# Layer 0 of a four-layer kernel on eight cores: head transposes ahead of a layer-2 projection, weight scale and two quantising passes moved up

## The chip, the cores and the metric

The kernel runs on all 8 cores of one Trainium2 chip, cores 0 to 3 on one die and 4 to 7 on the other. Each core takes one of the eight sequences of the batch and computes it from start to end; the cores exchange nothing. The metric is device microseconds of the slowest core, as the median of several runs. A core has TensorE (PE, with PEld for its weight loads), VectorE (DVE), ScalarE (ACT), GpSimd (POOL) and SyncE (SP), which issues the DMAs. The engines run their own instruction lists in order and meet at semaphores.

## The reference

The model has four layers, 0 to 3. Each adds to x (8 sequences of 128 rows, 256 wide) an attention to a context and then a feed-forward part, both weighted by the tanh of a gate. Layer 0 and the context side of layer 2 bear on the change.

The attention of layer 0 goes over the core's own context of 128 rows with 32 heads of width 8: the projections of queries, keys and values, an RMS norm of each head's queries and keys, softmax of the scaled scores, the weighted values, and x plus the gated result.

The feed-forward part of layer 0 has quantised weights. Its input is normed, rotated by a Hadamard matrix of 256, and rounded to 8-bit steps per row. A weight matrix is divided by the mean of its absolute values, rounded, and clipped to -1, 0 and 1:

```python
scale = jnp.clip(jnp.mean(jnp.abs(w)), EPS)
q = jnp.clip(jnp.round(w / scale), -1.0, 1.0) * scale
```

Gate and up are 256 to 1024; silu(gate) times up is rotated by a Hadamard matrix of 1024, rounded per row, and multiplied by the quantised down matrix.

Layer 1 follows with an attention of many projections and wide weights (C in the kernel) and a feed-forward part (D). The attention of layer 2 (E) takes its keys and values from the contexts of all eight sequences, 1024 rows. Its keys and values do not depend on x, so the kernel projects, rounds and transposes them while the first layers run.

## The kernel before, in words

`program` writes one list of instructions per engine and part: A_tensor, A_scalar, A_gpsimd and A_vector for the attention of layer 0, then B_ for its feed-forward part, C_ to H_ for the rest, joined in that order at the bottom. Nothing is planned at run time: the order of an engine's list is the order of its work, and flags (semaphores) order it against the other engines. SyncE issues all DMAs from one list of names (line 2090): x, the own context, the weights of A, gates, the other contexts, E_bias, E_kv (the key and value weights of layer 2), B_gate, B_up, B_down, the Hadamard matrices, and the weights of C.

**The attention, A.** TensorE projects keys, queries and values. ScalarE squares, VectorE sums the squares per head and finds the inverse roots by three Newton steps, then writes the normed heads K and Q (normed_heads, line 399). `turn` (line 298) transposes them on TensorE, 8 blocks each; ScalarE copies one half of each (line 348), VectorE the other (line 407). Then come the scores in two halves of 16 heads (line 322, four operand groups, 32 instructions each), four exponentials per half on ScalarE (line 364), the PV pass of each half (line 331), VectorE's copy of each half (line 422), TensorE's transposes of it (line 338, four per half), and VectorE's division by the sums and the addition to X (lines 428, 429, 229).

**Layer-2 keys and values on the side.** The eight contexts are done in rounds r of two. `E_project(pe, r, halves)` (line 1440) multiplies two contexts by the key half (0, bank 7) or the value half (1, bank 6) of E_kv in eight matmuls, and `E_add_bias` (line 1450) adds the bias in two more. `E_keys` on VectorE takes the maximum per head, the step and its inverse, divides (line 1541), and rounds (line 1544). POOL multiplies by the step (E_scaled_keys, line 1510), and the product is split into three bf16 parts: E_high and E_middle on ScalarE, E_rest_of_high and E_low on POOL. `E_turn_keys` transposes the parts on TensorE, `E_keys_T` copies them out on ScalarE. `E_values_read` (line 1553) copies the values out. A later round waits for the bank of the one before.

In the kernel before, round 0's key projection stands in A_tensor ahead of `turn`, without its bias; the bias and the value projection stand between the two score halves.

**The feed-forward part, B.** `B_weight_sums` (line 479) sums the absolute values of gate, up or down over 2048 columns on VectorE; `B_weight_total` (line 486) adds the partitions with a matrix of ones on TensorE, gate and up together (group 0, in a bank that TOTALS names), down alone (group 1); `B_weight_scale` (lines 491, 492) makes scale and inverse. `B_magic` (line 496) on ScalarE multiplies a weight by the inverse and adds 1.5 * 2^23, which rounds it; `B_unmagic` (line 500) takes the constant off again into bf16; `B_clamp` (line 504) on VectorE clips to -1 and 1. The first is called the first weight pass here, the second the second pass. In B_tensor, X is transposed (`turn_x`, line 221), copied by ScalarE (`x_T`), and rotated (line 242 with had256); `quantise` on VectorE (from line 597) rounds the rows; TensorE transposes them (line 515), ScalarE copies (line 559), and gate and up are multiplied, with the value projection of round 1 between them. `C_prepare` on VectorE prepares small factors for C while the rotation runs. VectorE multiplies silu and up (line 630) and does three butterfly steps of the second rotation; TensorE does the rest of it with had128 (lines 530, 535).

**Order before around the change.** VectorE in A_vector: copies of the turned heads, sum of gate, E_keys of round 0, sum of up, copies of the two PV halves, scale, output. TensorE: second PV pass, total, output transposes. ScalarE: exponentials of the first half, value copy of round 0, exponentials of the second half, E_high, first pass of gate; in B_scalar, after X: second pass of gate, E_middle, first pass of up, copy of the quantised rows, second pass of up. VectorE in B_vector: clamp of gate, E_keys of round 1, clamp of up. The total of group 0 lay in bank 7, and so waited for E_keys of round 0 to have read the keys there.

Of the kernel before, what the change touches and what calls it, by code (L numbers as in the profile page):

```python
# [85 lines left out]
def program(nc, t, out):  # L86
    with ExitStack() as ctx:
# [198 lines left out]
        def A_tensor(pe):  # L286
# [20 lines left out]
            E_project(pe, 0, (0,), bias=False)  # L307
# [6 lines left out]
            for half in range(2):  # L314
                if half:
                    E_add_bias(pe, 0)
                    E_project(pe, 0, (1,))
                    pe.wait_ge(A_exp.sem, A_exp.at(3))
                for m in range(4):
                    for j in range(4):  # L320
                        rows_ = slice(32 * j, 32 * j + DA)
                        last = nc.tensor.matmul(PS[:, j, m * P:(m + 1) * P], A_T[K_][rows_, 4 * half + m, :],
                                                A_T[Q_][rows_, 4 * half + m, :], start=True, stop=True)
                        if m == 3:
                            last.then_inc(A_scores.sem, 1)
# [8 lines left out]
            B_weight_total(pe, 0)  # L334
            for half in range(2):
                pe.wait_ge(A_oTs.sem, A_oTs.at(half))
                for m in range(4):
                    last = nc.tensor.transpose(PS[:, A_OUT + half, m * P:(m + 1) * P], A_oT[:, half, m, :], ident[:])
                last.then_inc(A_o.sem, 1)

        def A_scalar(act, ch):
# [18 lines left out]
            for r in range(8):  # L360
                if r == 4:
                    E_values_read(act, 0)
                act.wait_ge(A_scores.sem, A_scores.at(r))
                nc.scalar.activation(A_p[:, r // 4, r % 4], PS[:, r % 4, :], ACT.Exp, scale=DA ** -0.5).then_inc(A_exp.sem, 1)
            E_high(act, 0)
            B_magic(act, ch, 0)
# [7 lines left out]
        def A_vector(dve, ch):  # L374
# [43 lines left out]
            E_keys(dve, ch, 0)  # L418
            B_weight_sums(dve, ch, 1)
            for half in range(2):  # L420
                dve.wait_ge(A_pv.sem, A_pv.at(half))
                nc.vector.tensor_copy(flat(A_oT[:, half]), PS[:, A_PV + half, :]).then_inc(A_oTs.sem, 1)
            B_weight_scale(dve, ch, 0)
# [33 lines left out]
        B_scaled = flag("B_scaled", 2)  # L457
        TOTALS = ((7, 0, 2), (5, 2, 3))
# [22 lines left out]
        def B_weight_total(pe, group_):  # L481
            bank, first, end = TOTALS[group_]
            pe.wait_ge(B_summed.sem, B_summed.at(end - 1))
            if group_ == 0:
                pe.wait_ge(E_kread.sem, E_kread.at(0))
# [67 lines left out]
        def B_scalar(act, ch):  # L553
            x_T(act, LB, X_B)
            B_unmagic(act, ch, 0)
            E_middle(act, 0)
            B_magic(act, ch, 1)
            act.wait_ge(B_qturned.sem, B_qturned.at(0))
            nc.scalar.copy(flat(B_qT), PS[:, X_B, 0:P].bitcast(BF16)).then_inc(B_qTs.sem, 1)  # L559
            B_unmagic(act, ch, 1)  # L560
# [30 lines left out]
        def B_vector(dve, ch):  # L591
# [30 lines left out]
            B_clamp(dve, 0)  # L622
            E_keys(dve, ch, 1)
            B_clamp(dve, 1)
# [1657 lines left out]
```

## Time and profile before

| what | value |
|---|---|
| time, median of 3 runs | 265.81 us (264.77 to 270.04) |
| profiled execution, its own time | 264.29 us |
| its span on the slowest core (core 4) | 262.5 us |
| spans of the eight cores | 256.7 to 262.5 us |
| busy on core 4: PE, DVE, ACT, POOL | 207.2, 180.5, 135.9, 93.6 us |
| chain of waits by engine | PE 37%, DVE 31%, ACT 13%, issue 8%, DMA 4%, POOL 4% |

The time of a run is that of the slowest core with what lies around its span. The profiled execution is one run, so sums made with its durations are sums against 264.29 us. Busy shares are averages over eight parts with different limits; the change touches about the first quarter of the span, so the timeline and the chain of waits of that stretch say more than the shares. The span of a matmul group is from the start of its first to the modelled end of its last instruction. The granted clock of TensorE (PEclk) is given as a share of full speed.

### The profile page before, as it was taken

The numbers are of one execution on the slowest core, as the hardware profiler recorded it, in microseconds if no ns is written. First come the engines' busy times: TensorE is split into PE (matmuls) and PEld (weight loads), VectorE is DVE, ScalarE is ACT, GpSimd is POOL, SyncE is SP. The second block draws the span as 40 slices with busy tenths as digits, with TensorE's granted clock in tenths as the row PEclk, the third lists the DMA queues.
The fourth block names the chain that finished last, engine by engine and source line by source line (L and its number), as shares of the span: only waits on it lengthen the run. The fifth ranks groups of instructions, "written<-read, shape, count | busy, mean of one in ns | idle before, by whom it ended". The sixth has DMA issues, their size and how long they took to land.

```text
span 262.5 us, 4063 instructions; the slowest of 8 cores (256.7 to 262.5 us)
## 1 busy us (share of the span) xinstructions
PE 207.2 (79%) x1401; PEld 153.0 (58%) x1408; DVE 180.5 (69%) x482; ACT 135.9 (52%) x309; POOL 93.6 (36%) x137
## 2 busy tenths in 40 slices
PE   0868577978985999798899899795467767997595
PEld 0557354845633556567677789683134445683494
DVE  5329788987999979999897417134799993655022
ACT  1205688376245687766430319420588994444430
POOL 5060141304444544555351690301277780101100
PEclk9979979799998699999999899979797997999889
DMA  5997995004440389999700598000000000000000
GB/s 132 284 353 262 351 330 206 2 0 165 171 80 2 65 290 350 282 294 318 221 0 0 137 308 281 4 0 0 0 2 0 4 1 2 0 0 0 2 0 20
DMA packets 11893, 32.27 MB, mean 123 GB/s; under 512 B 6217, under 2 KB 7890, under 8 KB 9570
## 3 DMA queue, kind: packets, MB, share of 16 engines
q1 hardware_dynamic: 11874, 32.02, 38.6%
q8 instruction: 11, 0.18, 0.3%
q14 instruction: 8, 0.07, 0.1%
HBM read 30.84 MB, written 0.13 MB: 118 GB/s over the span
## 4 chain that ended last, share of the span: by engine, by line
PE 37%; DVE 31%; ACT 13%; issue 8%; DMA 4%; POOL 4%; SPq 2%; POOLq 0%; DVEq 0%; ACTq 0%
PE PS L242 16%; DMA E_kv<-in_E_kv 4%; PE PS L1440 3%; DVE small L1757 3%; DVE C_stats L735 3%; ACT front L1296 2%; DVE front L749 2%; PE PS L1272 2%; ACT front L1708 2%; SPq L2090 2%; PE PS L912 2%; DVE X L1886 2%; DVE front L1764 1%; DVE front L1100 1%; DVE front L1098 1%
## 5 line engine op out<-in xcount | busy, mean ns | idle before, releaser
L242 PE MATMUL PS<-back,front 128*128 128x512 f32 x48 | 23.9, 633 | 0.0
L1440 PE MATMUL PS<-E_kv,ctxT 128*128 128x256 f32 x64 | 18.6, 442 | 3.8 <-DMA E_kv<-in_E_kv 3.0
L1708 ACT ACTIVATE front<-PS,small 128x1024 f32<-128x1024 f32 x16 | 19.3, 1207 | 3.7 <-POOL small L1724 3.6
L1757 DVE TENSOR_REDUCE small<-PS 128x1 f32<-128x1024 f32 x16 | 19.4, 1222 | 2.3 <-PE PS L1647 2.2
L975 ACT ACTIVATE front<-PS,C_top 128x128 f32<-128x128 f32 x32 | 11.3, 368 | 13.0 <-DVE C_top L1081 13.0
L1440 PEld LDWEIGHTS PS<-E_kv,ctxT 128*128 128x128 f32 x64 | 13.7, 221 | 6.9 <-issue 4.6
L743 POOL TENSOR_TENSOR C_rstd<-C_rstd,minus_half 128x4 f32<-128x4 f32 x12 | 12.4, 1030 | 12.1 <-DVE C_rstd L740 12.1
L950 ACT ACTIVATE front<-PS,C_offset,C_rstd 128x128 f32<-128x128 f32 x32 | 12.2, 483 | 7.0 <-POOL C_offset L1013 7.0
L242 PE MATMUL PS<-front,back 128*128 128x128 f32 (+1 forms) x103 | 14.8, 306 | 1.3 <-ACT back L559 0.7
L912 PE MATMUL PS<-back,front 128*128 128x256 f32 x64 | 15.3, 382 | 0.2 <-POOL front L1034 0.2
L1724 POOL TENSOR_SCALAR small<-small,ln 128x1 f32<-128x1 f32 x16 | 9.8, 612 | 14.0 <-DVE small L1757 13.7
L242 PEld LDWEIGHTS PS<-front,back 128*128 128x128 f32 (+1 forms) x104 | 13.2, 206 | 2.2 <-issue 0.7
L242 PEld LDWEIGHTS PS<-back,front 128*128 128x128 f32 x48 | 9.1, 202 | 8.3 <-issue 8.0
L242 PEld LDWEIGHTS PS<-E_vq,front 128*128 128x128 bf16 x128 | 4.4, 97 | 15.2 <-ACT front L1702 13.1
L226 ACT COPY xT<-PS 128x256 f32<-128x256 f32 x5 | 1.9, 372 | 21.6 <-PE PS L221 21.6
L912 PEld LDWEIGHTS PS<-back,front 128*128 128x128 f32 x64 | 11.6, 190 | 2.3 <-POOL front L1034 0.6
L1647 PE MATMUL PS<-E_kT,front 128*128 128x512 bf16 x27 | 9.9, 455 | 3.6 <-ACT front L1696 1.7
L1764 DVE TENSOR_SCALAR front<-front 128x1024 bf16<-128x1024 f32 x16 | 11.4, 722 | 1.5 <-ACT front L1708 1.5
L242 PE MATMUL PS<-E_vq,front 128*128 128x16 bf16 x128 | 5.8, 171 | 8.3 <-ACT front L1702 8.3
L735 DVE BATCH_NORM_STATS2 C_stats<-PS 128x6 f32<-128x128 f32 x48 | 10.6, 284 | 1.0 <-PE PS L242 0.9
L1025 POOL TENSOR_TENSOR front<-front,C_sum 128x512 f32<-128x512 f32 x8 | 8.4, 1048 | 7.4 <-DVE C_sum L1089 7.4
L1034 POOL TENSOR_TENSOR front<-front 128x512 f32<-128x512 f32 x7 | 8.1, 1156 | 7.5 <-DVE front L749 7.5
(364 smaller groups left out, 559.1 us busy)
## 6 DMA issues: line engine op xcount, KB each, us to landing
back<-in_C_proj SPq DMA_DIRECT2D x1, 4096.0 KB, 15.7
back<-in_C_qx SPq DMA_DIRECT2D x1, 2048.0 KB, 25.3
back<-in_C_q SPq DMA_DIRECT2D x1, 2048.0 KB, 7.6
back<-in_F_w SPq DMA_DIRECT2D x2, 1024.0 KB
front<-in_B_gate SPq DMA_DIRECT2D x1, 1024.0 KB, 12.1
front<-in_B_up SPq DMA_DIRECT2D x1, 1024.0 KB, 14.2
front<-in_B_down SPq DMA_DIRECT2D x1, 1024.0 KB, 16.8
back<-in_C_kx SPq DMA_DIRECT2D x1, 1024.0 KB, 18.4
```

The source lines that it names most:

```text
L242: last = nc.tensor.matmul(dst, a, b, start=n == 0, stop=n == len(pairs) - 1)
L735: ch.mark(nc.vector.bn_stats(C_stats[:, n, h, :], PS[:, bank, h * P:(h + 1) * P]))
L743: return nc.gpsimd.tensor_tensor(C_rstd[:, n, :], C_rstd[:, n, :], minus_half[:, 0:4], ALU.pow)
L912: last = nc.tensor.matmul(PS[:, OUT_BANK, 0:D], C_[u % 2]["cat"][:, h, :], wC["proj"][:, 4 * block_of(u) + h, :], start=u == 0 and h == 0, ...
L950: last = nc.scalar.activation(C_[u % 2]["qn"][:, h, :], PS[:, Q_BANK[u % 2], h * P:(h + 1) * P], ACT.Identity, scale=C_rstd[:, 1 + u % 2, ...
L975: last = nc.scalar.activation(C_[u % 2]["p"][:, h, :], PS[:, S_BANK, h * P:(h + 1) * P], ACT.Exp, bias=C_top[:, u % 2, h:h + 1], accum_out ...
L1440: nc.tensor.matmul(PS[:, bank, b * D:(b + 1) * D], ctxT[:, 2 * r + b, k, :], wE_kv[:, k, half * D:(half + 1) * D], start=k == 0 and b == 0 ...
L1647: last = nc.tensor.matmul(PS[:, E_SCORES[u % 3] + n, :], E_qT[:, u % 2, u // 2, :], E_kT[:, u // 2, n * 512:(n + 1) * 512], start=True, st ...
L1708: nc.scalar.activation(E_e[:, u % 2], two(E_SCORES[u % 3]), ACT.Exp, scale=small[:, u:u + 1], bias=small[:, 48 + u:49 + u], accum_out=smal ...
L1724: nc.gpsimd.tensor_scalar(small[:, 48 + u:49 + u], small[:, 80 + u:81 + u], small[:, 32 + u:33 + u], ln_255[:], ALU.mult, ALU.add).then_in ...
L1757: nc.vector.tensor_reduce(small[:, 80 + u:81 + u], two(E_SCORES[u % 3]), AX.X, ALU.max).then_inc(E_top.sem, 1)
L1764: nc.vector.tensor_scalar(E_pb[:, u % 2], E_e[:, u % 2], MAGIC, MAGIC - 1.0, ALU.add, ALU.subtract).then_inc(E_pbs.sem, 1)
```

## The change

On TensorE the key projection of round 0 moves from ahead of `turn` to between the two score halves, bias included, and the value projection of round 0 moves from there to the end of A_tensor, behind the output transposes, with a wait for the scale (its bank 6 now holds the total). The total of gate and up moves from behind the second PV pass to between the two PV passes, and its wait for the key read goes. On VectorE the sum of up comes directly after that of gate, then the scale, and E_keys of round 0 stands between the copies of the two PV halves. On ScalarE both first passes come at the end of A_scalar, ahead of E_high; the value copy of round 0 moves behind the second pass of gate, and the second pass of up ahead of the copy of the quantised rows. In B_vector both clamps stand ahead of E_keys of round 1. No DMA is added, removed or moved, and POOL's list stays as it was.

```diff
--- before.py
+++ after.py
@@ -304,7 +304,6 @@
             matmuls(PS[:, A_BANK[Q_], 0:D], [(xT[:, k, :], wA_q[:, k, :]) for k in range(KC)]).then_inc(A_projected.sem, 1)
             loaded(pe, "A_v")
             matmuls(PS[:, A_V, 0:D], [(ctxT[:, 0, k, :], wA_kv[:, k, D:2 * D]) for k in range(KC)]).then_inc(A_values.sem, 1)
-            E_project(pe, 0, (0,), bias=False)
             pe.wait_ge(A_vs.sem, A_vs.at())
             turn(K_)
             turn(Q_)
@@ -313,8 +312,7 @@
             pe.wait_ge(A_T_dve.sem, A_T_dve.at(Q_))
             for half in range(2):
                 if half:
-                    E_add_bias(pe, 0)
-                    E_project(pe, 0, (1,))
+                    E_project(pe, 0, (0,))
                     pe.wait_ge(A_exp.sem, A_exp.at(3))
                 for m in range(4):
                     for j in range(4):
@@ -331,12 +329,15 @@
                         last = nc.tensor.matmul(PS[32 * j:32 * j + 32, A_PV + half, m * P:(m + 1) * P], A_v1[:, 4 * half + m + TA * j, :],
                                                 A_p[:, half, j, m * P:(m + 1) * P], start=True, stop=True)
                 last.then_inc(A_pv.sem, 1)
-            B_weight_total(pe, 0)
+                if half == 0:
+                    B_weight_total(pe, 0)
             for half in range(2):
                 pe.wait_ge(A_oTs.sem, A_oTs.at(half))
                 for m in range(4):
                     last = nc.tensor.transpose(PS[:, A_OUT + half, m * P:(m + 1) * P], A_oT[:, half, m, :], ident[:])
                 last.then_inc(A_o.sem, 1)
+            pe.wait_ge(B_scaled.sem, B_scaled.at(0))
+            E_project(pe, 0, (1,))
 
         def A_scalar(act, ch):
             def squares(n):
@@ -358,12 +359,11 @@
             nc.scalar.activation(gates[:], gates[:], ACT.Tanh).then_inc(gates_ready.sem, 1)
             turned(Q_)
             for r in range(8):
-                if r == 4:
-                    E_values_read(act, 0)
                 act.wait_ge(A_scores.sem, A_scores.at(r))
                 nc.scalar.activation(A_p[:, r // 4, r % 4], PS[:, r % 4, :], ACT.Exp, scale=DA ** -0.5).then_inc(A_exp.sem, 1)
+            B_magic(act, ch, 0)
+            B_magic(act, ch, 1)
             E_high(act, 0)
-            B_magic(act, ch, 0)
 
         def A_gpsimd(pool, ch):
             norm_power(pool, ch, LA)
@@ -415,12 +415,13 @@
             turned(K_)
             turned(Q_)
             B_weight_sums(dve, ch, 0)
-            E_keys(dve, ch, 0)
             B_weight_sums(dve, ch, 1)
+            B_weight_scale(dve, ch, 0)
             for half in range(2):
                 dve.wait_ge(A_pv.sem, A_pv.at(half))
                 nc.vector.tensor_copy(flat(A_oT[:, half]), PS[:, A_PV + half, :]).then_inc(A_oTs.sem, 1)
-            B_weight_scale(dve, ch, 0)
+                if half == 0:
+                    E_keys(dve, ch, 0)
             dve.wait_ge(gates_ready.sem, gates_ready.at())
             dve.wait_ge(A_o.sem, A_o.at(1))
             o = PS[:, A_OUT:A_OUT + 2, :].rearrange("p half (m j d) -> p j (half m) d", m=4, j=4)
@@ -455,7 +456,7 @@
         B_summed = flag("B_summed_F_diff", 3)
         B_total = flag("B_total_H_down", 2)
         B_scaled = flag("B_scaled", 2)
-        TOTALS = ((7, 0, 2), (5, 2, 3))
+        TOTALS = ((6, 0, 2), (5, 2, 3))
         B_whole = flag("B_whole_H_yTs", 3)
         B_quantised = flag("B_quantised", 3)
         B_rotated = flag("B_rotated_G_scores")
@@ -481,8 +482,6 @@
         def B_weight_total(pe, group_):
             bank, first, end = TOTALS[group_]
             pe.wait_ge(B_summed.sem, B_summed.at(end - 1))
-            if group_ == 0:
-                pe.wait_ge(E_kread.sem, E_kread.at(0))
             nc.tensor.matmul(PS[:, bank, first:end], ones[:], B_abs[:, first:end], start=True, stop=True).then_inc(B_total.sem, 1)
 
         def B_weight_scale(dve, ch, group_):
@@ -553,11 +552,11 @@
         def B_scalar(act, ch):
             x_T(act, LB, X_B)
             B_unmagic(act, ch, 0)
+            E_values_read(act, 0)
             E_middle(act, 0)
-            B_magic(act, ch, 1)
+            B_unmagic(act, ch, 1)
             act.wait_ge(B_qturned.sem, B_qturned.at(0))
             nc.scalar.copy(flat(B_qT), PS[:, X_B, 0:P].bitcast(BF16)).then_inc(B_qTs.sem, 1)
-            B_unmagic(act, ch, 1)
             nc.scalar.activation(unread_silu[:], eps5[:], ACT.Silu)
             for n in range(2):
                 act.wait_ge(B_gate.sem, B_gate.at(n))
@@ -620,8 +619,8 @@
 
             quantise([(PS[:, ROT_B, 1:D], lambda: dve.wait_ge(B_rotated.sem, B_rotated.at()))], B_h[:, 1:D], B_q[:, 1:D], rstd[:], 0, scales_x)
             B_clamp(dve, 0)
+            B_clamp(dve, 1)
             E_keys(dve, ch, 1)
-            B_clamp(dve, 1)
 
             for n in range(2):
                 c = slice(n * 512, (n + 1) * 512)
```

## Rows read from the trace of the kernel before

**Rows 1.** Spans and mean granted clock of two of the eight cores.

```profile
core 0: 262.2 us, clock 0.928
...
core 4: 262.5 us, clock 0.928
```

**Rows 2.** Timeline, core 4, first 32 us: start, us, engine, line, operation [idle before <-releaser].

```profile
14.41 0.76 DVE L399 TENSOR_TENSOR back<-PS,back 128x256 f32<-128x256 f32 x2
...
15.13 3.44 PE L1440 MATMUL PS<-E_kv,ctxT 128*128 128x256 f32 x8 [3.03 <-DMA E_kv<-in_E_kv]
...
21.18 2.27 DVE L479 TENSOR_REDUCE B_abs<-front 128x1 f32<-128x2048 f32 x1
...
22.57 2.06 ACT L364 ACTIVATE back<-PS 128x512 f32<-128x512 f32 x4 [1.85 <-PE PS L322]
...
22.74 1.89 PE L1440 MATMUL PS<-E_kv,ctxT 128*128 128x256 f32 x8
23.37 0.68 DVE L1525 TENSOR_REDUCE E_steps<-PS 128x32 f32<-128x512 f32 x1
...
25.41 0.43 DVE L1544 TENSOR_SCALAR back<-back 128x512 f32<-128x512 f32 x1
...
28.09 1.08 PE L331 MATMUL PS<-back 128*32 128x128 f32 x32 [1.12 <-ACT back L364]
...
29.24 0.69 DVE L422 COPY back<-PS 128x512 f32<-128x512 f32 x1 [0.60 <-PE PS L331]
29.34 1.30 PE L338 MATMUL PS<-ident,back 128*128 128x128 f32 x8
...
31.60 0.48 DVE L229 SCALAR_TENSOR_TENSOR X<-back,gates,X 128x256 f32<-128x256 f32 x1
```

**Rows 3.** Chain of waits, core 4: start us, us, what.

```profile
18.58 1.97 PE PS L298 x16
...
45.64 3.23 PE PS L1440 x8
```

**Rows 4.** Timeline, core 4, 32 to 53 us.

```profile
32.14 0.44 PE L221 MATMUL PS<-ident,X 128*128 128x128 f32 x2 [1.50 <-DVE X L229]
...
32.88 2.00 ACT L500 ACTIVATE front<-front,magic 128x2048 bf16<-128x2048 f32 x1
...
33.13 2.04 PE L242 MATMUL PS<-had,xT 128*128 128x256 f32 x4 [0.55 <-ACT xT L226]
...
34.84 0.62 ACT L1474 CAST back<-back 128x512 bf16<-128x512 f32 x1
...
35.69 0.42 DVE L597 TENSOR_REDUCE small<-PS 128x1 f32<-128x255 f32 x1 [0.53 <-PE PS L242]
...
38.27 0.37 ACT L559 COPY back<-PS 128x256 bf16<-128x256 bf16 x1 [0.82 <-PE PS L515]
...
41.77 1.04 PE L242 MATMUL PS<-front,back 128*128 128x512 bf16 x4
...
42.67 0.75 DVE L630 SCALAR_TENSOR_TENSOR back<-PS,small,back 128x512 f32<-128x512 f32 x1 [0.95 <-ACT back L564]
...
52.89 0.16 DVE L491 TENSOR_SCALAR B_wscale<-PS 128x1 f32<-128x1 f32 x1 [0.77 <-PE PS L486]
```

**Rows 5.** Windows of core 0: stretch, length, busy us of each engine, PEclk, DMA share, GB/s.

```profile
19.75:21.50 1.75, 1.75 (x10) 1.74 (x9) 0.00 (x0) 0.65 (x2) 0.00 (x0) 0.50 1.02 337
```

**Rows 6.** DMA issues, core 4: KB, us from issue to landing.

```profile
front<-in_B_gate SPq DMA_DIRECT2D x1, 1024.0 KB, 12.1
front<-in_B_up SPq DMA_DIRECT2D x1, 1024.0 KB, 14.2
```

**Rows 7.** Timeline, core 4, SyncE's issues of the two weights.

```profile
5.89 0.67 SPq L2090 DMA_DIRECT2D front<-in_B_gate  x1
...
6.59 0.71 SPq L2090 DMA_DIRECT2D front<-in_B_up  x1
```

**Rows 8.** Windows of core 4.

```profile
33.20:35.20 2.00, 2.00 (x5) 1.64 (x6) 1.92 (x9) 2.00 (x2) 1.60 (x2) 0.50 1.10 369
```

**Rows 9.** Timeline, core 2, 17 us.

```profile
17.82 3.75 PE L1440 MATMUL PS<-E_kv,ctxT 128*128 128x256 f32 x8 [5.72 <-DMA E_kv<-in_E_kv]
```

## The prediction

> **What bounds the kernel now.** I read the spans of the cores first [rows 1]: core 4 ends last, so its trace carries the sum; the profiled execution took 264.29 us around its span of 262.5. Everything the change touches lies in the first 62 us, so next I read the start of the timeline [rows 2]. The heads of layer 0 are normed at 15.17 (14.41 + 0.76), but TensorE, which has sat idle for 3.03 us, is held until 15.13 by the landing of E_kv, for a layer-2 key projection that stands in front of the head transposes. It takes 3.44 us; the same eight matmuls take 1.89 further down. The transposes then take 1.97, from 18.58 to 20.55 [rows 3]. VectorE, ScalarE and TensorE hand on to each other until the second PV pass at 28.09 [rows 2]; VectorE copies its result at 29.24 to 29.93, and X is written at 32.08.
>
> From there to 42.67 the order is: X transposed on TensorE, the Hadamard rotation, quantising on VectorE, the quantised rows copied by ScalarE at 38.27, gate, a layer-2 projection, up, and the first product [rows 4]. Much later one wait is left that this change can reach: VectorE idles 0.77 us before 52.89, waiting for TensorE [rows 4], which had run a key projection at 45.64 in 3.23 us [rows 3].
>
> **The change, part by part.** *Heads first.* Normed K is ready at about 14.8, so the transposes begin near 14.9 instead of 18.58. Their price depends on the clock. Hot they took 1.97; on core 0, at a granted clock of 0.50 (1.2 of 2.4 GHz), about 10 ran in 1.75 us [rows 5], so 16 cost 2.8 and, with the shared ends, up to 3.4. The 3.03 us idle is still ahead of them, so I take 3.2, near the cold end: they end at 18.1, 2.4 earlier; with the two prices as ends, 2.2 to 3.7 earlier. The Trainium skill, "TensorE: Matmul & The Clock Gate" (What's actually happening), says that TensorE is throttled by default and that activity releases it, which speaks against this move: the projection paid for the warming, and the transposes come to pay. By that rule they cost 1.2 to 1.4 more than 1.97 and without it nothing more; the trace agrees, with 0.50 on core 0.
>
> *What follows.* Q is copied by 18.85 instead of 21.26. From there to the second PV pass the chain keeps its length: the key projection now stands between the two score passes, where the value projection stood, and ran there in 1.89 beside four exponentials of 2.06 [rows 2]. So the second PV pass would run at 25.7 to 26.75, 2.4 earlier. ScalarE's copy of the values leaves this stretch too, which is worth nothing, as the scores were awaited there.
>
> *VectorE then becomes the bound.* The two weight sums, 2.27 each, run from 18.9 to 23.5. Their data is there: gate was issued at 5.89 and up at 6.59 [rows 7], and they landed 12.1 and 14.2 later [rows 6], at 18.0 and 20.8. On TensorE the total now waits for both sums; queued behind that wait is the second PV pass, but the total comes after the first PV pass, near 24.6, so it waits for nothing and ends at 24.9. VectorE waits for it: scale (two small instructions, 0.35 with gaps) to 25.35, copy of the first half (0.69) to 26.05, the key steps E_keys from 23.37 to 25.84 in the old trace [rows 2], 2.47, to 28.55, copy of the second half to 29.25. Before, that copy ended at 29.93. Of 2.4 us, 0.7 is left: the PV result stands for 1.8 us behind E_keys. That is what is late next.
>
> *X and the value projection.* From that copy to X took 2.15 (29.93 to 32.08); so X at 31.4. But TensorE now has the whole value projection of layer 2 ahead of X's transposes. It starts at about 29.95, behind the output transposes, and costs about 2.05 hot with its bias (1.89 and a small rest) and 3.7 cold: 32.0 or 33.65, against 32.14. Its added wait for the scale costs nothing: that is done at 25.35. I take the hot value: the engine goes straight on from the transposes. So 0.6 of the 0.7 is given back, and X's transposes are 0.1 earlier.
>
> *ScalarE.* Both first passes (taken as long as the second ones, 2.0 to 2.1 each) now run between 25.4 and 29.8, beside E_keys and the output; E_high behind them is needed only after X. One pass less after X, but both second passes now stand ahead of the copy of the quantised rows: from X's transposes 0.74 to the first [rows 4], then 2.00, the value copy (0.6, an estimate from the 0.62 of the cast beside it), the cast 0.62, 2.00 and gaps: 6.1, so 38.15, against 38.27. The rotation ran at a clock of 0.50 from 33.13 to 35.17 [rows 4, 8]; straight after the value projection it could run in about 1.0. That is hidden: VectorE idled 0.53 before 35.69 for it, and ScalarE is later than VectorE in any case. No DMA is moved, and POOL's order stays.
>
> *Clamps first.* The second clamp needs ScalarE's second pass and holds E_keys behind it until about 38.9; E_keys then ends near 41.6. Up is still released by TensorE's own queue (gate, then the projection): 41.77 becomes 41.65, and the first half of up is done at 42.2. The first product had waited until 42.67 for SiLU [rows 4]; ScalarE is free of the second pass by then, so SiLU comes earlier. Gain 0.45.
>
> *Later.* With SiLU earlier, TensorE's next bursts move closer together, so the key projection that took 3.23 [rows 3] may run in 1.89; VectorE recovers at most its 0.77. I take 0.6, bounds 0 and 0.77. The bank of the total (6 for 7) and the wait for the key read that it drops cost nothing either way: its result is read long before the value projection overwrites it.
>
> Sum on core 4: 0.45 + 0.6 = 1.05, so 264.29 becomes 263.2. Other cores gain more: on core 2 the first projection began at 17.82 [rows 9], 2.7 later than on core 4, and that wait goes too; but the slowest core gives the time. The runs shown have a median of 265.81, 1.5 above the profiled one, and a lowest of 264.77; for that I add 0.4: **263.6**.
>
> **Rivals.** *Slower: the value projection runs cold.* TensorE sat idle 1.12 us before 28.09 and 1.50 before 32.14 [rows 2, 4], and at 33.20 the clock was 0.50 [rows 8]. In the new order it idles some 2 us between the transposes of the first and the second output half, as E_keys holds the copy. If the clock falls there, the projection costs 3.7, X is turned at 33.65, and all behind it is 1.6 later than in my sum; only the later 0.6 stays. It decides as soon as X's transposes start after 32.6. Time: 264.29 + 1.2 - 0.6 = 264.9, with 0.4 for the runs 265.3; with the clock falling again in the rotation and later, up to 266.5. The Trainium skill's page "TensorE: Matmul & The Clock Gate" (What's actually happening), by which inactivity throttles, would have it so. The gap of 1.12 us was followed by no lower clock: the second PV pass took as long as the passes at full clock need, 1.08. A gap of 2 lies beyond both that were seen, hence a good share of the chance. Chance 0.25.
>
> *Faster: late landings set the runs.* Where the slowest core is one like core 2, 2.7 us later at E_kv, it gains 2 to 2.5 rather than 1: 261.5 to 262.5. For it: core 0, at 262.2 close behind [rows 1], was still at its transposes at 21.5 [rows 5], when core 4 had ended them at 20.55. Against it: in this execution core 4 was slowest. Chance 0.18.
>
> *Nothing arrives.* The sums are the bound if up lands late, say 2 us: the total then stands before the second PV pass, VectorE's chain slips as much, and X comes where it came: 264.3 to 265.3. Chance 0.10. The forecast keeps 0.47.
>
> **How the numbers follow.** 263.6 is the forecast's time. The range 261.2 to 266.4 takes in the faster case, the empty one and nearly all of the cold one. About 2% (5.3 us) is what a measurement of this kernel can tell from no change; no case reaches that. For what the traces don't show of the other 200 us I leave 0.07 faster and 0.05 slower.
>
> **What would show it.** Right: transposes at 14.9 with no DMA named ahead; VectorE never idle for PV half 1 but the PV result waiting for E_keys; X's transposes released by TensorE's own projection, not by X; up released by TensorE's queue. Wrong: a granted clock of 0.50 in the value projection; X's transposes away from 32.0 by over 0.5; the total released by a DMA; a first product that still waits for SiLU.

## The result: slower by 1 to 2%, with TensorE at its lower clock in layer 0

The changed kernel has a median of 269.43 us (269.13 to 272.42, five runs). Its ratio to the kernel before is 1.023, interval 1.0172 to 1.0288. The same kernel compared once more gave 269.05 us and 1.0107, interval 1.0041 to 1.0174. So it is slower, on one side or the other of 2%; 263.6 was forecast, and 269.43 lies above the range. (The ratios leave out executions in which a die was disturbed or that ran over 1.5% above the kernel's fastest, while the medians count all, so that the kernel before, with a median of 269.71 over the five runs beside these, is the faster one all the same.)

The profiled execution took 269.13 us. First the cores of the changed kernel: span in us, mean granted clock.

```profile
core 0: 259.0 us, clock 0.941
core 1: 267.3 us, clock 0.898
...
core 6: 265.7 us, clock 0.910
core 7: 265.9 us, clock 0.910
```

Before, the spans lay between 256.7 and 262.5 [rows 1]. Core 0 is now 3.2 us shorter than it was then, core 1 4.8 us longer than the slowest core before. The span follows the clock: 8.3 us between cores 0 and 1 over 0.043. Where core 1 lost its clock is in its timeline (start, duration, engine, line, operation, in brackets the idle time before it and what ended it).

```profile
14.84 3.65 PE L298 MATMUL PS<-ident,back 128*128 128x128 f32 x16 [3.72 <-DVE back L399]
...
19.36 2.09 PE L320 MATMUL PS<-back 8*128 8x128 f32 x32 [0.88 <-DVE back L407]
...
21.38 3.78 PE L1439 MATMUL PS<-E_kv,ctxT 128*128 128x256 f32 x8
...
25.52 2.09 PE L320 MATMUL PS<-back 8*128 8x128 f32 x32
...
27.54 1.94 PE L329 MATMUL PS<-back 128*32 128x128 f32 x32
...
29.93 1.93 PE L329 MATMUL PS<-back 128*32 128x128 f32 x32
30.03 0.16 DVE L490 TENSOR_SCALAR B_wscale<-PS 128x2 f32<-128x2 f32 x1 [4.83 <-PE PS L485]
...
34.93 3.06 PE L1439 MATMUL PS<-E_kv,ctxT 128*128 128x256 f32 x8
...
38.05 0.38 PE L221 MATMUL PS<-ident,X 128*128 128x128 f32 x2
...
47.48 0.75 DVE L629 SCALAR_TENSOR_TENSOR back<-PS,small,back 128x512 f32<-128x512 f32 x1
```

Read it from the top. The head transposes start at 14.84, released by VectorE's norm and no longer by a transfer, and cost 3.65. Then every block of TensorE up to the second PV pass takes 1.8 to 1.9 times what it takes on core 0 below. VectorE idles 4.83 us ahead of the scale, because TensorE reaches the total late. The second PV pass starts at 29.93 instead of 28.09 [rows 2], X is transposed at 38.05 instead of 32.14 and the first product is at 47.48 instead of 42.67 [rows 4]. That last difference is 4.8 us, which is also the difference of the slowest spans, 267.3 to 262.5. The windows of core 1 show why (stretch, length, busy us of PE, PEld, DVE, ACT and POOL, granted clock, DMA share, GB/s).

```profile
10.00:13.00 3.00, 1.12 (x5) 0.64 (x4) 1.94 (x9) 0.76 (x2) 0.00 (x0) 1.00 1.01 200
...
22.00:26.00 4.00, 4.00 (x18) 2.78 (x20) 2.29 (x1) 1.50 (x4) 0.00 (x0) 0.50 1.03 338
26.00:30.00 4.00, 4.00 (x70) 3.28 (x70) 0.00 (x0) 2.06 (x4) 0.00 (x0) 0.50 0.99 328
```

The granted clock stood at 1.00 (2.4 GHz) up to 13 us and fell while TensorE waited 3.72 us for the norm. It is 0.50 (1.2 GHz) through both later stretches, with TensorE the only engine without a pause, and is back at 1.00 only at about 37.5. Core 0 shows the same code at the upper level.

```profile
14.98 3.50 PE L298 MATMUL PS<-ident,back 128*128 128x128 f32 x16 [2.99 <-DVE back L399]
...
19.36 1.17 PE L320 MATMUL PS<-back 8*128 8x128 f32 x32 [0.87 <-DVE back L407]
...
20.46 1.99 PE L1439 MATMUL PS<-E_kv,ctxT 128*128 128x256 f32 x8
...
25.95 1.08 PE L329 MATMUL PS<-back 128*32 128x128 f32 x32 [0.81 <-ACT back L363]
...
28.08 0.43 DVE L1543 TENSOR_SCALAR back<-back 128x512 f32<-128x512 f32 x1
28.43 0.68 DVE L422 COPY back<-PS 128x512 f32<-128x512 f32 x1
...
29.66 1.89 PE L1439 MATMUL PS<-E_kv,ctxT 128*128 128x256 f32 x8
...
31.61 0.38 PE L221 MATMUL PS<-ident,X 128*128 128x128 f32 x2
...
37.18 0.37 ACT L559 COPY back<-PS 128x256 bf16<-128x256 bf16 x1
...
41.26 0.74 DVE L629 SCALAR_TENSOR_TENSOR back<-PS,small,back 128x512 f32<-128x512 f32 x1
...
41.49 1.06 POOL L1509 TENSOR_TENSOR back<-back,E_steps 128x512 f32<-128x512 f32 x1 [3.08 <-DVE back L1543]
...
42.04 0.79 DVE L634 TENSOR_TENSOR back<-back 128x256 f32<-128x256 f32 x1
...
43.16 1.96 PE L1439 MATMUL PS<-E_kv,ctxT 128*128 128x256 f32 x8 [0.75 <-ACT E_kT L1478]
```

Here only the transposes are slow; the clock is back at 19.0, ahead of the scores. Between these two cores lie the others: in layer 0 the clock is at 0.50 from about 14 us (16 on core 2) to 24.5 on cores 3 and 4, to 26.5 on core 2, and to 31 on cores 6 and 7, where it falls once more from 34 to 38. On core 5 it falls late, from 26 to 33.

The steps of layer 0, as means over the eight cores of each profiled execution, worked out from the starts in the timelines: the first score pass (S1); from there to the second PV pass (PV2); to X; to X's transposes; to the first product; to the X of the feed-forward block (XB); and the latest XB of a core. "After 2" is the second execution of the changed kernel.

| kernel | S1 | S1 to PV2 | to X | to X's transposes | to product | to XB | latest XB |
|---|---|---|---|---|---|---|---|
| before | 22.21 | 6.68 | 3.51 | 0.54 | 10.60 | 17.81 | 63.73 |
| after | 19.20 | 9.18 | 5.46 | 1.50 | 9.54 | 18.39 | 66.68 |
| after 2 (e9) | 18.91 | 8.24 | 5.16 | 0.95 | 9.60 | 18.16 | 65.05 |
| e1 | 22.66 | 6.98 | 5.72 | 1.61 | 9.51 | 18.34 | 68.11 |
| e2 | 17.73 | 6.95 | 5.44 | 1.33 | 9.56 | 18.30 | 61.35 |
| e3 | 18.85 | 8.82 | 5.16 | 0.54 | 12.89 | 17.73 | 68.12 |
| e4 | 19.30 | 9.83 | 3.51 | 0.54 | 10.94 | 17.73 | 63.68 |
| e5 | 21.19 | 6.70 | 3.85 | 0.54 | 10.65 | 17.73 | 64.04 |
| e6 | 17.79 | 7.08 | 4.63 | 1.47 | 9.45 | 17.85 | 60.40 |
| e7 | 17.81 | 7.07 | 6.12 | 0.82 | 9.64 | 18.38 | 63.13 |
| e8 | 17.84 | 7.21 | 5.53 | 0.54 | 13.03 | 17.73 | 64.11 |
| e10 | 17.72 | 8.50 | 3.51 | 0.54 | 10.96 | 17.73 | 59.56 |
| e11 | 17.96 | 8.34 | 3.78 | 0.83 | 9.43 | 18.09 | 61.31 |
| e12 | 22.19 | 6.68 | 4.83 | 0.54 | 10.95 | 17.75 | 64.82 |

The change brings the first scores 3.0 to 3.3 us forward and gives back 1.6 to 2.5 on the way to the second PV pass and 1.6 to 2.0 on the way from there to X. Not all of that is the clock: on core 0, at the upper level, the way from the second PV pass to X takes 4.83 where it took 3.51, and X's transposes 0.3 longer than before to follow.

### The profile page after: what moved, and what is told of

It is laid out like the page before. It is cut to its first block, busy times and chain, and to the rows that moved or that the text cites. A ratio compares the mean times of both kernels' runs of the same rounds, so it can differ in the third digit from the quotient of the medians.

```text
span 267.3 us, 4069 instructions; the slowest of 8 cores (259.0 to 267.3 us)
## 1 busy us (share of the span) xinstructions
PE 213.2 (80%) x1408; PEld 156.4 (58%) x1408; DVE 181.3 (68%) x482; ACT 136.3 (51%) x309; POOL 93.7 (35%) x137
## 4 chain that ended last, share of the span: by engine, by line
PE 39%; DVE 38%; ACT 11%; issue 6%; POOL 4%; POOLq 0%; DVEq 0%; ACTq 0%
PE PS L242 16%; DVE small L1756 4%; PE PS L1439 3%; DVE C_stats L734 2%; ACT front L1295 2%; PE PS L2005 2%; DVE front L748 2%; DVE front L1763 2%; PE PS L1271 2%; PE PS L320 2%; PE PS L911 1%; DVE X L1885 1%; ACT front L499 1%; DVE front L1099 1%; DVE front L1097 1%
## 5 line engine op out<-in xcount | busy, mean ns | idle before, releaser
L242 PE MATMUL PS<-back,front 128*128 128x512 f32 x48 | 23.1, 615 | 0.0
L974 ACT ACTIVATE front<-PS,C_top 128x128 f32<-128x128 f32 x32 | 11.3, 366 | 12.9 <-DVE C_top L1080 12.8
L1646 PE MATMUL PS<-E_kT,front 128*128 128x512 bf16 x32 | 11.4, 457 | 2.8 <-ACT front L1707 1.4
```

The costliest lines, as they stand in the source:

```text
L242: last = nc.tensor.matmul(dst, a, b, start=n == 0, stop=n == len(pairs) - 1)
L974: last = nc.scalar.activation(C_[u % 2]["p"][:, h, :], PS[:, S_BANK, h * P:(h + 1) * P], ACT.Exp, bias=C_top[:, u % 2, h:h + 1], accum_out ...
L1646: last = nc.tensor.matmul(PS[:, E_SCORES[u % 3] + n, :], E_qT[:, u % 2, u // 2, :], E_kT[:, u // 2, n * 512:(n + 1) * 512], start=True, st ...
```

## The experiments

**CLOCK**: the early key projection, taken from the front, had brought TensorE back to its upper level; without it the blocks behind run at 0.50. On core 4 before, the first stretch here is the projection, the second the scores:

```profile
15.50:18.50 3.00, 3.00 (x9) 2.27 (x8) 0.00 (x0) 0.00 (x0) 2.77 (x4) 0.50 0.98 330
19.00:22.00 3.00, 2.13 (x35) 1.92 (x36) 2.12 (x3) 1.28 (x3) 0.61 (x1) 1.00 0.93 329
```

**ORDER**: the new order costs by itself, whatever the clock: E_keys between the two PV copies, the value projection ahead of X's transposes.

**e1: the key projection back ahead of the heads, all else new.**

```
+            E_project(pe, 0, (0,), bias=False)
             pe.wait_ge(A_vs.sem, A_vs.at())
...
-                    E_project(pe, 0, (0,))
+                    E_add_bias(pe, 0)
```

> The changed kernel with one part undone: the key projection of round 0 stands ahead of the head transposes again, and only its bias stays between the score halves. Theory CLOCK (what was lost is TensorE's clock: with no projection ahead of the transposes it stays at 0.50 through transposes, scores and PV on most cores): the clock is back at 1.00 before the scores on every core as in the kernel before, X's transposes lie between 29 and 35 us on all cores instead of up to 38, and the ratio to the kernel before is 0.985 to 1.000. Rival ORDER (the value projection ahead of X's transposes and both second passes ahead of the copy of the quantised rows cost the time on every core): nothing of that is undone here, so the ratio stays at 1.01 to 1.03.

Measured: 1.0199 (1.0114 to 1.0284), 271.33 us. As slow as the change; CLOCK in its simple form missed. The timeline of core 6:

```profile
18.29 3.75 PE L1440 MATMUL PS<-E_kv,ctxT 128*128 128x256 f32 x8 [7.57 <-DMA E_kv<-in_E_kv]
...
28.38 1.17 PE L321 MATMUL PS<-back 8*128 8x128 f32 x32 [1.78 <-ACT back L364]
29.49 1.84 PE L330 MATMUL PS<-back 128*32 128x128 f32 x32
...
36.35 3.50 PE L1440 MATMUL PS<-E_kv,ctxT 128*128 128x256 f32 x8
```

The wait for E_kv is back, and ahead of the scores the theory holds: on all eight cores the clock is at 1.00 again before the first of them, as in the kernel before, where after the change it was so on two. But only the bias stands between the score passes now: TensorE idles 1.78 us there, its next PV pass takes 1.84 instead of 1.08, and the value projection 3.50. On all eight cores the clock falls a second time between 22.5 and 30 us. The fall has moved, not gone.

**e2: the changed kernel, with six matmuls of 256 columns that nothing reads, in TensorE's idle time ahead of the heads.**

```
             matmuls(PS[:, A_V, 0:D], ...).then_inc(A_values.sem, 1)
+            for _ in range(6):
+                nc.tensor.matmul(PS[:, 7, 0:D], ident[:], wA_q[:, 0, :], start=True, stop=True)
             pe.wait_ge(A_vs.sem, A_vs.at())
```

> The changed kernel with six matmuls of 128x256 added on TensorE between the value projection of layer 0 and the head transposes, into an unused bank; nothing reads their result. At half clock they take about 2.6 us and end before the heads are normed. CLOCK: stretches at 0.50 in the first 40 us become shorter on most cores, transposes still begin near 14.9, X's transposes come at 31 to 34 on most cores, ratio 0.98 to 1.00. ORDER: six more matmuls change nothing or cost, ratio 1.01 to 1.03.

Measured: 0.9943 (0.9885 to 1.0001), 264.83 us. No instruction of the changed kernel is moved, yet the slowdown is gone. Core 1 again, windows and then timeline:

```profile
12.00:14.00 2.00, 1.66 (x8) 1.13 (x6) 1.73 (x9) 0.00 (x0) 0.00 (x0) 1.00 0.91 196
...
22.00:26.00 4.00, 2.53 (x71) 1.98 (x68) 3.32 (x5) 2.74 (x5) 0.00 (x0) 1.00 0.97 294
```

```profile
17.60 1.17 PE L322 MATMUL PS<-back 8*128 8x128 f32 x32 [0.88 <-DVE back L409]
...
18.71 1.99 PE L1441 MATMUL PS<-E_kv,ctxT 128*128 128x256 f32 x8
...
24.82 1.08 PE L331 MATMUL PS<-back 128*32 128x128 f32 x32
...
31.36 0.38 PE L221 MATMUL PS<-ident,X 128*128 128x128 f32 x2
```

Clock 1.00 ahead of the heads and in the stretch that stood at 0.50, scores 1.17 for 2.09, X's transposes 31.36 for 38.05. The transposes of the heads took 1.94 and the scores 1.17 on all eight cores. ORDER can't explain this; CLOCK does. On cores 3, 5 and 7 it still falls to 0.50, from 26 us or later to 33, where TensorE waits for the second copy (the 1.33 in the table).

**e3: the value projection behind the rotation instead of ahead of X's transposes.**

```
-            pe.wait_ge(B_scaled.sem, B_scaled.at(0))
-            E_project(pe, 0, (1,))
...
+            pe.wait_ge(B_scaled.sem, B_scaled.at(0))      # in B_tensor, behind the rotation
+            E_project(pe, 0, (1,))
```

> The changed kernel with the value projection of round 0 moved from ahead of X's transposes to behind the Hadamard rotation; all else as changed. ORDER: X's transposes follow X at once, 0.6 us earlier on a core whose clock is full and up to 3 us on one at 0.50, and the ratio falls to 1.00 or below. CLOCK: the stretch at 0.50 in layer 0 stays, the rotation runs at 0.50 again in more cores, and the ratio stays at 1.01 to 1.03.

Measured: 1.0128 (1.0023 to 1.0232), 270.74 us. X's transposes follow X at once (0.54), but the first product comes 12.9 us behind them instead of 9.5: ScalarE's copy of the values, which stands ahead of the copy of the quantised rows with a cast and a weight pass between, now waits 3.01 us for this projection. In the timeline of core 0 that copy starts at 39.80; it was at 37.18 after the change, behind a transpose 0.5 later than this one.

```profile
31.14 0.44 PE L221 MATMUL PS<-ident,X 128*128 128x128 f32 x2 [1.50 <-DVE X L229]
36.90 0.58 ACT L1552 COPY E_v<-PS 128x512 f32<-128x512 f32 x1 [3.01 <-PE PS L1449]
...
39.80 0.36 ACT L559 COPY back<-PS 128x256 bf16<-128x256 bf16 x1
```

**e4: the kernel before, with the key projection alone moved between the score passes.**

```
-            E_project(pe, 0, (0,), bias=False)
...
-                    E_add_bias(pe, 0)
+                    E_project(pe, 0, (0,))
                     E_project(pe, 0, (1,))
```

> The kernel before with one part alone: the key projection of round 0 moved from ahead of the head transposes to between the score halves, with its bias, in front of the value projection that stands there. CLOCK: the stretch at 0.50 from about 14 us lasts past 24 us on several cores, ratio 1.01 to 1.03 though nothing else is changed. ORDER: the E_kv wait and 3.4 us of projection leave the front, about 2 us come back between the score halves, ratio 0.99 to 1.00.

Measured: 1.0128 (1.0035 to 1.0221), 269.48 us. "Heads first" alone is enough to lose. Core 1:

```profile
19.40 2.09 PE L321 MATMUL PS<-back 8*128 8x128 f32 x32 [0.88 <-DVE back L406]
21.41 3.78 PE L1439 MATMUL PS<-E_kv,ctxT 128*128 128x256 f32 x8
```

These are the prices of core 1 above, with VectorE's and ScalarE's old order; on cores 0, 1 and 2 the clock stays at 0.50 to 25.5 us or later. But the latest XB of this execution is no later than before (63.68 for 63.73) and the mean 0.5 later, and the slowest core, core 1, needs 203.8 us behind it, where no core needed over 201.5 before. How the 1.3% divides between layer 0 and the rest isn't shown.

**e10: e4 with the six matmuls of e2.**

```
+            for _ in range(6):
+                nc.tensor.matmul(PS[:, 7, 0:D], ident[:], wA_q[:, 0, :], start=True, stop=True)
             pe.wait_ge(A_vs.sem, A_vs.at())
```

> The kernel before with heads first alone (as in the run with that part alone, ratio 1.013) and the six added matmuls ahead of the transposes. CLOCK: the transposes and scores run at full clock, X's transposes come at 29.5 to 31 us instead of 31.9 to 35.7, ratio 0.985 to 1.00; the sign of this part hangs on the clock alone. If heads first is worth nothing even so: ratio 1.005 to 1.02.

Measured: 0.9971 (0.9916 to 1.0026). Core 1:

```profile
14.77 1.94 PE L298 MATMUL PS<-ident,back 128*128 128x128 f32 x16 [1.13 <-DVE back L400]
17.59 1.17 PE L323 MATMUL PS<-back 8*128 8x128 f32 x32 [0.88 <-DVE back L408]
18.69 1.99 PE L1441 MATMUL PS<-E_kv,ctxT 128*128 128x256 f32 x8
```

X's transposes lie at 29.95 to 30.49 on all eight cores, against 29.3 to 35.5 before. The move that cost 1.3% costs nothing once the idle time ahead of it is filled, and the two intervals lie apart: CLOCK, shown a second time, without the rest of the change.

**e5: the six matmuls in the kernel before.**

```
+            for _ in range(6):
+                nc.tensor.matmul(PS[:, 6, 0:D], ident[:], wA_q[:, 0, :], start=True, stop=True)
             E_project(pe, 0, (0,), bias=False)
```

> The kernel before with the six added matmuls behind the value projection of layer 0, ahead of the key projection that waits for E_kv; nothing reads their result. Theory CLOCK: the key projection and the transposes run at full clock where they ran at 0.50, so layer 0 is 1 to 2 us shorter, but the wait for E_kv (14 to 18 us) stays ahead of the transposes: ratio 0.99 to 1.00, and X's transposes later than in the changed kernel with the same six matmuls (29.8 to 33.5). Rival FILL (the added matmuls alone make the gain, and the new order is worth nothing): X's transposes as early as there, ratio 0.994 or below.

Measured: 0.9967 (0.9912 to 1.0023), 265.05 us. The wait for E_kv stays (transposes at 15.7 to 21.2). Filled, the old order (0.9967), heads first alone (0.9971) and the whole change (0.9943) have intervals that overlap: what the order is worth by itself isn't settled by these runs. They do show that, filled, the whole change is no slower than the kernel before.

**e12: both projections of layer 2 back in their old places, the rest of the change kept.**

```
+            E_project(pe, 0, (0,), bias=False)
...
-                    E_project(pe, 0, (0,))
+                    E_add_bias(pe, 0)
+                    E_project(pe, 0, (1,))
...
+                    pe.wait_ge(A_exp.sem, A_exp.at(4))    # ahead of the total, now in bank 0
...
-            pe.wait_ge(B_scaled.sem, B_scaled.at(0))
-            E_project(pe, 0, (1,))
```

> The changed kernel with TensorE's two projections of round 0 back at their places of before (key ahead of the head transposes, its bias and the value projection between the score halves); sums, scale, both first passes ahead of X, passes, clamps and the place of the total stay as changed (the total lies in bank 0, behind the fifth exponential). Theory CLOCK: as in the kernel before the clock is at 1.00 from the transposes to the second PV pass, the wait for E_kv is back, X's transposes follow X at once at 29 to 35 us, and the ratio is 0.985 to 1.00: the loss lies in the moved projections. Rival ORDER (passes, total and VectorE's order cost): ratio 1.01 or above as in the changed kernel.

Measured: 1.0086 (1.0038 to 1.0134), 268.3 us. Up to the second PV pass it is the kernel before (6.68 in both), and CLOCK alone would have left the rest alike too. It isn't: here is ORDER's part, 4.83 for 3.51 from that pass to X, and the ratio's interval lies above 1. So ORDER costs too; in e2 the earlier start makes up for it. Core 6:

```profile
27.16 1.08 PE L331 MATMUL PS<-back 128*32 128x128 f32 x32 [0.81 <-ACT back L364]
...
29.64 0.68 DVE L423 COPY back<-PS 128x512 f32<-128x512 f32 x1
...
32.54 0.69 PE L221 MATMUL PS<-ident,X 128*128 128x128 f32 x2 [1.50 <-DVE X L229]
```

The PV result is there at 28.24 and VectorE copies it at 29.64: E_keys between the copies costs 1.3 us wherever the front doesn't come earlier. On this core the clock is at 0.50 from about 32 to 39 us besides, where it was from 32.5 to 36 before.

**e6: e2, with the first half of E_keys (the steps) ahead of the scale, the rest between the copies.**

```
             B_weight_sums(dve, ch, 1)
+            E_key_steps(dve, ch, 0)
             B_weight_scale(dve, ch, 0)
...
-                    E_keys(dve, ch, 0)
+                    E_keys_whole(dve, 0)
```

> The changed kernel with the six added matmuls and VectorE's layer-2 key steps split: maximum, step and inverse between the weight sums and the scale, where VectorE waited 1.58 us for the total on core 0, and only division and rounding between the two PV copies. If the second PV result waits behind E_keys, as the prediction put it, the second copy follows the second PV pass at once, X comes 1.0 to 1.3 us earlier than with the six matmuls alone, and TensorE's gap between the two output transposes shrinks from 1.5 to below 0.6 us, so that fewer cores fall to 0.50 near 26 us: ratio 0.98 to 0.99. If VectorE was not the bound there: X as before, ratio 0.994.

Measured: 0.9995 (0.9937 to 1.0053), 264.92 us. Core 7:

```profile
25.55 0.68 DVE L425 COPY back<-PS 128x512 f32<-128x512 f32 x1
26.29 0.66 PE L339 MATMUL PS<-ident,back 128*128 128x128 f32 x4 [0.29 <-DVE back L425]
```

The second copy follows the PV pass at once and X's transposes come at 28.5 to 28.8 on three cores. On the other five TensorE is at 0.50 from 24.5 or later, and they come at 30.3 to 33.2. XB is 3.1 us earlier than before in the mean and the mean span is 257.6 for 260.3, but the slowest core has 262.9 for 262.5: behind XB it needed 202.5 us at a clock of 0.91, while the others needed 197.1 to 201.3. A gain of the mean isn't a gain of the slowest core.

**e7: e2, with six more matmuls between the output transposes of the two halves.**

```
                 last.then_inc(A_o.sem, 1)
+                if half == 0:
+                    for _ in range(6):
+                        nc.tensor.matmul(PS[:, 2, 0:D], ident[:], wA_q[:, 0, :], start=True, stop=True)
```

> The changed kernel with the six added matmuls and six more between the transposes of the first and second output half, where TensorE sits idle 1.5 us and the clock fell to 0.50 at 26 us on three of eight cores. CLOCK: no core is at 0.50 at 26 to 33 us, X's transposes lie at 29.8 to 31.5 on all cores, ratio 0.985 to 0.995. If the clock there costs nothing: as with the six alone, 0.994; if the added work itself delays the second half, up to 1.00.

Measured: 1.0048 (0.9997 to 1.0099), 266.59 us. X's transposes now follow X by 0.82 instead of 1.33, the value projection is fast, though the clock still falls on cores 1 and 6 ahead of it; but X is 0.7 later behind the second PV pass (6.12 for 5.44): the added work stands ahead of the second half's transposes. What the clock gave, the work took.

**e8: e2 with e3's move.**

```
+            for _ in range(6):
+                nc.tensor.matmul(PS[:, 7, 0:D], ident[:], wA_q[:, 0, :], start=True, stop=True)
...
-            pe.wait_ge(B_scaled.sem, B_scaled.at(0))
-            E_project(pe, 0, (1,))
...
+            pe.wait_ge(B_scaled.sem, B_scaled.at(0))
+            E_project(pe, 0, (1,))
```

> The changed kernel with the six added matmuls and the value projection moved behind the rotation. ORDER: with the clock at 1.00 the projection costs X's transposes 0.4 to 0.8 us on every core and up to 2 at 0.50; moved, X's transposes start within 0.1 us of X, ratio 0.985 to 0.99. CLOCK: without it TensorE has nothing between output transposes and X, the clock falls to 0.50 near 30 us on most cores and the rotation runs at half clock, ratio 0.995 to 1.01.

Measured: 1.0202 (1.0049 to 1.0356), 269.61 us: 13.0 us from X's transposes to the first product, as in e3. With the clock held in front, the value projection is still better ahead of X's transposes. (On all eight cores the clock is at 0.50 for 3 us or more between 24.5 and 39 here, so the clock has a part in this too.)

**e9: the changed kernel once more, beside e10 and e11.**

```
(no edit)
```

> The changed kernel once more, unaltered, beside kernels with added matmuls. Theory CLOCK: cores again split into those whose clock returns at 18.5 (X turned near 31.6) and those at 0.50 to 24 or 31 (X turned 33 to 38), ratio 1.01 to 1.03, and the mean clock over cores lower than in the kernel before. Rival CHANCE (the first reading was a draw of few runs): ratio 0.99 to 1.005.

Measured: 1.0107, as told above; latest XB 65.05, slowest span 266.8 (core 1) beside a mean of 260.9. The loss is there again, of another size: how long the clock stays down differs from execution to execution.

**e11: e6, with three more matmuls between the total and the second PV pass.**

```
                 if half == 0:
                     B_weight_total(pe, 0)
+                    pe.wait_ge(A_exp.sem, A_exp.at(4))
+                    for _ in range(3):
+                        nc.tensor.matmul(PS[:, 0, 0:D], ident[:], wA_q[:, 0, :], start=True, stop=True)
```

> The changed kernel with six added matmuls, the split key steps, and three more matmuls between the total and the second PV pass, behind the fifth exponential. CLOCK: the cores that fell to 0.50 at 24.5 to 29.5 us (five of eight with the split alone) become fewer, X's transposes come at 28.5 to 31 on most, ratio 0.985 to 0.995. If the clock falls there all the same: 1.00.

Measured: 0.9892 (0.9839 to 0.9945), the one version whose interval lies below 1, by about 1%; it is faster than the changed kernel in both of that one's comparisons. Its interval overlaps that of e2. X's transposes come at 29.2 to 30.9 on six cores and at 33.7 and 33.9 on two. On one of those, core 1, a landing sets it:

```profile
20.38 2.29 DVE L486 TENSOR_REDUCE B_abs<-front 128x1 f32<-128x2048 f32 x1 [2.74 <-DMA front<-in_B_gate]
...
25.21 0.59 PE L491 MATMUL PS<-B_abs,ones 128*128 128x2 f32 x2 [1.95 <-DVE B_abs L486]
...
28.50 1.94 PE L331 MATMUL PS<-back 128*32 128x128 f32 x32
```

Gate lands at 20.4, VectorE's sums end late, the total waits 1.95 us and holds the second PV pass, which comes at 28.50 and at the lower clock.

## Why the prediction was wrong, step by step

- **Heads first: right, at a price just above the upper end.** Transposes at 14.84 and 14.98 on the two cores shown, where 14.9 was forecast, in 3.65 and 3.50, where 3.2 was taken with 3.4 as its upper end; the first scores at 19.2 in the mean.
- **"From there to the second PV pass the chain keeps its length": this step failed.** It was taken over from rows at the upper level (1.89 for the projection, and a PV pass of 1.08 at its end). It kept its length on core 0 (25.95; 25.7 was forecast) and took 10.57 us on core 1 for 6.59 on core 0: 2 × 0.92 more for the scores, 1.79 for the key projection, 0.86 for the first PV pass; that is 4.5 for the 4.0 that are missing, as core 0 waits for ScalarE in between. The prediction priced the lower clock for the transposes alone, and they did come to pay; the bill of the removed projection was also with all that stands behind them. That key projection was the warming for everything up to the second PV pass: put back in e1, it has the clock at 1.00 before the first scores on all eight cores, and the six matmuls in its stead (e2 against the change, e10 against e4) give 0.9943 for 1.011 to 1.023 and 0.9971 for 1.0128.
- **The PV result waits behind E_keys: right.** On core 0 the second pass ends at 27.03 and the copy starts at 28.43, 1.4 us for 1.8; from PV2 to X 5.2 to 5.5 in the mean, as the sum had it, 1.3 of it shown alone by e12.
- **X and the value projection: right on the cores at the upper level.** 31.61 on core 0 where 32.0 was forecast. The cold rival's fall, in the gap between the output transposes, came on cores 5, 6 and 7, where TensorE idles 1.98 to 2.04 us there: the projection takes 3.26 to 3.42. On core 1 the clock is still down from before and it takes 3.06, with X at 36.10 and its transposes at 38.05. So that rival named a cause that did act, with a chance of 0.25, but not the fall ahead of the heads, which makes X late first; its price (up to 266.5) was too small.
- **ScalarE and the clamps: right, and too small.** The copy of the quantised rows comes 5.6 us behind X's transposes on core 0 (6.1 forecast), up is released by TensorE's queue, the first product doesn't wait for SiLU. From X's transposes to it 9.54 for 10.60 in the mean: 1.06 gained, where the times forecast, 32.0 to 42.2, made it 10.2.
- **The later key projection at full clock: right.** It takes 1.96 at 43.16 on core 0 and 1.97 on core 4, where 3.23 stood [rows 3].
- **Not in the sum.** From the first product to XB 0.4 to 0.6 more in the mean (on core 4 itself 18.08 for 18.32, as the later wait is gone there). Of it 0.35 on core 0 and 0.13 on core 1 are one multiply of VectorE that now meets a multiply of POOL: 0.79 and 0.56 for 0.43. On cores 5 to 7 it is another 1.1 us: the clock is low again there, and this rotation, 2.05 on core 0, takes 3.68 on core 7:

```profile
54.68 3.68 PE L534 MATMUL PS<-had,back 128*128 128x128 f32 x16
```

- **"Late landings set the runs" and "nothing arrives".** Late landings did set the start before, and the change did end that: the first scores lay at 18.6 to 24.7 us over the cores, and now at 17.2 to 19.7. What the late cores gained there the clock took back. "Nothing arrives", weights that land late and a total that holds the second PV pass, came true on single cores: on core 5 of the changed kernel the total waits 1.90 us for the sums, and in e11 above 1.95.
- **Reading core 4 alone** was part of it. The sum was made for the one core that had been slowest; the cores behave alike until the clock decides, and then differ by 6.7 us at X's transposes (31.61 to 38.27).

What stays open: from XB to the end a core needs 197 to 205 us in these kernels, before too (197.1 to 201.5), by falls of the clock that none of these runs ties to an edit: the longest, 204.5 in e9 and 204.8 in e7, go with a clock of 0.91 and 0.90 in that stretch, the 197.0 and 197.1 with 0.95. On the slowest core of e6 they gave back what layer 0 had gained, so a gain of one or two us there needn't be seen in the ratio, and a loss there, as in e4, needn't be the whole of it.

## What to carry to other kernels

When a block is taken out from ahead of others, price those behind it at both levels of the clock, up to the next point that restores it; the row to look for is the granted clock of the stretch where the block stood. If no useful work fits into such an idle time, some matmuls that nobody reads, behind the last ready work and ahead of the wait, can take the loss away, as six of them did here (0.9943 for 1.011 to 1.023); where they stand ahead of ready work, as in e7, they cost what they bring. And look at all cores: where the slowest one gives the time, a gain on one core and a loss on another is a loss.

## What the runs showed of the hardware

- TensorE was busy 4.00 of 4.00 us in two successive stretches on core 1, with scores, a projection and PV, and the granted clock stayed at 0.50; with six matmuls in the idle time ahead of the heads it was 1.00 for the same work. The Trainium skill, "TensorE: Matmul & The Clock Gate" (What's actually happening), says that the throttled state is the default and that activity releases it; e2 agrees; on core 1 of the changed kernel the clock stayed down beside full busy time.
- One program, at one start (19.36), took 6.59 us from the scores to the second PV pass on core 0 and 10.57 on core 1.
- VectorE's multiply of two tiles in SBUF took 0.79 beside POOL's multiply and 0.43 without. The Trainium skill, "SBUF — State Buffer" (SBUF: two separate sides), says that a VectorE operation with two SBUF inputs and a GpSimd operation that reads SBUF share a pair of ports that one of them holds while the other waits; the trace agrees.
